# Second attention: later places for VectorE's moments, bias and division, an earlier one for GpSimd's root

## The diff under test

The order of instructions is altered on four engines. On ScalarE the exponentials of bank (0, 2) go ahead of the normalising of the experts' input. On TensorE the weighing of the last group's second half goes ahead of the transposes of that input. On VectorE the aggregation of the router norm's moments stands behind maximum (0, 2), its bias behind (1, 1), the moments of the next sequence's norm behind (1, 2), and the first division by the softmax sums behind (2, 3). On GpSimd the router norm's root stands ahead of the sum of the experts' two results. No instruction is added, taken away or changed in size.

```diff
 # act_attention, second attention
                     exp(EXPS, 0, 1)
                     values()
+                    exp(EXPS, 0, 2)
                     experts_input()
                     more(1)
-                    exp(EXPS, 0, 2)
                     part(1)
 # pe_attention
                     banks(1, 3)
+                    weigh(LAST, 3, 1)
                     input_columns()
                     more(1)
-                    weigh(LAST, 3, 1)
                     banks(2, 0)
 # dve_attention
                     t_stats(0)
                     maxima(0, 1)
-                    t_stats(1)
                     send_to(0)
                     maxima(0, 2)
                     send_to(1)
+                    t_stats(1)
                     maxima(0, 3)
                     send_to(2)
                     maxima(1, 0)
                     send_to(3)
                     more(1)
+                    maxima(1, 1)
                     t_stats(2)
-                    maxima(1, 1)
                     more(2)
+                    maxima(1, 2)
                     norms(-1)
-                    maxima(1, 2)
                     maxima(1, 3)
...
                     choose(2)
+                    maxima(2, 3)
                     normed(0)
-                    maxima(2, 3)
                     maxima(3, 0)
 # pool_attention
-                if COMBINE in on_ and li:
-                    pool_sum(pool, b[0], slot)
                 if li:
                     if RTE in on_:
                         pool_rstd(pool, TN, "t", V[RTE], sl[RTE])
+                    if COMBINE in on_:
+                        pool_sum(pool, b[0], slot)
```

## The computation

```python
x = x + attn_a(layernorm(x))   # 8 heads, causal, hd 16, output projection
x = x + ffn(layernorm(x))      # logits -> top 2 of 8 experts -> relu MLP 128-512-128 -> layernorm(tgt + sum)
x = x + attn_b(layernorm(x))   # 16 heads, hd 8, no mask, softmax over 256 keys, no output projection
x = x + ffn(layernorm(x))      # the same experts once more
```

## Baseline

| | |
|---|---|
| median of 3 runs | 967.17 us (965.33 to 972.08) |
| profiled execution | 961.79 us, span 960.0 us |
| TensorE matmuls busy, whole span | 792.3 us, 83% |
| VectorE busy | 618.7 us, 64% |
| ScalarE busy | 475.8 us, 50% |
| GpSimd busy | 452.1 us, 47% |
| stretch 580 to 600 us: TensorE, VectorE, ScalarE, GpSimd | 18.24, 17.32, 14.71, 11.90 us of 20 |

### One profiled run, no edit

How to read it: one execution, slowest core, us unless ns; L and a number is a source line. 1 busy time by engine, 2 the same in 40 slices (tenths; PEclk the granted TensorE clock), 3 DMA queues, 4 the chain that set the end, 5 groups by cost and what they waited for, 6 DMA issues and landing times.

```text
span 960.0 us, 20761 instructions
## 1 busy us (share of the span) xinstructions
PE 792.3 (83%) x6244; PEld 570.3 (59%) x6270; DVE 618.7 (64%) x2219; ACT 475.8 (50%) x1130; POOL 452.1 (47%) x581
## 2 busy tenths in 40 slices
PE   3789989987887999924899999999998779999920
PEld 1455666654776898922455555555553568999920
DVE  3556666673544566544888898888875455566657
ACT  3366666654222343312477777777767213343324
POOL 3013455444444476541333665755233545666643
PEclk9999999997977999965799999999998779999975
DMA  7544555524456777814534444444320647777754
GB/s 203 136 104 119 135 133 133 133 70 137 123 152 190 219 229 221 238 52 115 144 102 121 126 125 134 119 133 129 88 79 25 192 132 232 234 226 232 229 159 121
DMA packets 111663, 142.23 MB, mean 148 GB/s; under 512 B 14913, under 2 KB 90561, under 8 KB 108993
## 3 DMA queue, kind: packets, MB, share of 16 engines
q1 hardware_dynamic: 102480, 122.19, 46.2%
q0 software_dynamic: 9088, 18.89, 5.9%
HBM read 102.89 MB, written 36.66 MB: 145 GB/s over the span
## 4 chain that ended last, share of the span: by engine, by line
PE 56%; DVE 15%; issue 8%; DMA 6%; ACT 6%; SPq 4%; POOL 2%; another core or an unknown queue 2%; POOLq 0%; DVEq 0%; ACTq 0%
PE attn L1445 13%; PE attn L735 7%; PE score L1436 6%; PE max L1436 6%; PE max L701 6%; DVE mx L984 5%; PE score L677 5%; PE misc L771 3%; PE misc L743 2%; PE misc L801 2%; ACT prob L454 2%; DMA qst<-scr 2%; PE attn L1425 1%; ACT parts L471 1%
## 5 line engine op out<-in xcount | busy, mean ns | idle before, releaser
L984 DVE TENSOR_REDUCE mx<-max 128x2 f32<-128x512 f32 x352 | 236.9, 682 | 77.5 <-PE max L701 69.8
L454 ACT ACTIVATE prob<-score 128x512 f32<-128x512 f32 x352 | 206.5, 602 | 108.0 <-PE score L677 96.4
L1521 POOL DMA_INDIRECT ys<-yt,idw x156 | 150.8, 967 | 141.9 <-DVE yt L1496 114.4
L1268 POOL DMA_INDIRECT xs<-row,index x128 | 129.1, 1009 | 147.4 <-ACT prob L454 124.6
L1445 PE MATMUL attn<-wsl,prob 128*128 128x128 f32 x1248 | 164.5, 285 | 19.0 <-issue 10.9
L1445 PEld LDWEIGHTS attn<-wsl,prob 128*128 128x128 f32 x1248 | 153.8, 198 | 24.1 <-issue 13.6
L701 PE MATMUL max<-kst,qst 72*128 72x256 bf16 (+2 forms) x768 | 140.6, 273 | 20.2 <-DVE mx L984 12.1
L677 PE MATMUL score<-qst,kst 74*128 74x256 bf16 (+2 forms) x768 | 136.3, 267 | 3.4 <-DVE mparts L1114 1.5
L1461 ACT ACTIVATE prob<-score,wsl 128x256 f32<-128x256 f32 x78 | 37.0, 474 | 195.9 <-PE score L1436 165.3
L735 PE MATMUL attn<-prob,vaug 128*32 128x256 f32 (+1 forms) x1536 | 117.7, 379 | 1.6 <-issue 0.8
L701 PEld LDWEIGHTS max<-kst,qst 72*128 72x128 bf16 (+1 forms) x768 | 61.8, 100 | 80.0 <-issue 35.1
(11 more groups left out here) (145 smaller groups left out, 1174.9 us busy)
## 6 DMA issues: line engine op xcount, KB each, us to landing
wsl<-in_wall SPq DMA_DIRECT2D x78, 578.0 KB
scr<-parts SPq DMA_DIRECT2D x32, 384.0 KB, 3.0
qst<-scr SPq DMA_DIRECT2D x64, 192.0 KB
xt<-xs SPq DMA_DIRECT2D x78, 132.0 KB
kst<-scr SPq DMA_DIRECT2D x16, 576.0 KB
row<-row SPq DMA_DIRECT2D x32, 128.0 KB
yg<-ys SPq DMA_DIRECT2D x32, 128.0 KB, 2.9
kst<-scr SPq DMA_DIRECT2D x16, 192.0 KB
```

The costliest lines, as they stand in the source:

```text
L454: nc.scalar.activation(prob[:, g % 2, k, :], pS[(g * NB + k) % 2][:, :], ACT.Exp)\
L984: nc.vector.tensor_reduce(mx[:, sl[4], a:a + 2 * n - 1:2], pM[(g * NB + k) % 2][:, :].rearrange("p (h w) -> p h w", h=n), axis=AX.X, op=AL ...
L1268: nc.gpsimd.indirect_dma_start(out=xs, out_offset=bass.IndirectOffsetOnAxis(ap=index[:, slot, c, k:k + 1], axis=0), in_=row[:, slot, c, k, ...
L1521: nc.gpsimd.indirect_dma_start(out=ys, out_offset=bass.IndirectOffsetOnAxis(ap=idw[:, k, c, 0:1].bitcast(U32), axis=0), in_=yt[:, k, c, :] ...
```

## Measured

Slower: a run takes 0.63% more time than it did.

The changed kernel is slower: 972.16 us median of 37 runs (964.88 to 978.3) against 965.84 us of 37 runs of the kernel before, a ratio of 1.0063 with a 95% interval of 1.0043 to 1.0082. In a later comparison, all on one chip, it was 968.49 us against 966.57 us, ratio 1.0036 (1.0002 to 1.007). The runs of the changed kernel are spread over 13 us, those of the kernel before over 21 us. A ratio leaves out the runs over 1.5% above the fastest of their kernel, which in the first comparison are 6 of 37 of the kernel before and none of the changed one; with all runs counted the means are 967.15 and 971.59 us there (a ratio of 1.0046) and 966.76 and 968.73 us in the later comparison (1.0020).

What follows compares the result with a forecast made beforehand. The prediction took a loop of engines, not one engine, as the bound, with steps of 17.61 us. Three effects over some 14 steps gave 3 us gained to 2 lost, likeliest 1 gained: 966 us, between 960 and 971.

Steps and rivals of the forecast that it cites:

- the exchange with TensorE's weighing: Second effect: exponential (0,2) before the normalisations on ScalarE, weighing put in front on TensorE; 0.1 us gained to 0.15 lost per step.
- the forecast sum: The three effects over some 14 full steps: between 3 us gained and 2 us lost, likeliest 1 us gained.
- The division: First effect: first division behind maximum (2,3); TensorE's 0.34 us wait mostly moves to the ranks, 0 to 0.1 us gained per step.
- GpSimd's root: Third effect: router root before GpSimd's sum, with the later bias, saves VectorE about 0.25 us of waiting; 0 gained per step.

## Looking back

### Why the prediction was wrong

The prediction was 966 us, 1 us gained, and the kernel came out slower by 0.63%, 972.16 us. The chance of most weight, within 1% either way, held; the direction and the range to 971 us didn't.

- **The main cause.** The move that costs is ScalarE's: the exponential of bank (0, 2) ahead of the two normalisations. By itself, in the kernel before, it made the kernel 1.0123 times as long (1.0073 to 1.0174). With it alone undone in the changed kernel, the ratio fell from 1.0036 to 0.9994, in one comparison on one chip (the intervals overlap); there the steady step was 17.6 us instead of 17.86. It takes away what the other moves gain: the 15 steps between the first and the last transpose of maxima in the second attention would take some 255.5 us without it, by estimate, and take 258.10 to 259.15 with it, against 258.71 to 258.87 in the kernel before. That explains a kernel which gains nothing. That it is slower than the kernel before goes along with a lower granted clock, 0.910 against 0.915 on average, and why the clock is lower stays open (last point).
- **How it costs.** The rows' inputs were ready, the exponential's were not. ScalarE stood 0.56 us between the starts of the values' copy and of the exponential, where it had begun the rows after 0.25 us. It works through its list in order, so the rows and the exponential of bank (0, 3) behind them all came later. The Trainium skill (PSUM — Partial Sum Buffer, "Engine vs sequencer instructions") says the queues of ScalarE, VectorE and GpSimd are strict FIFO; the trace agrees, as the ready rows went behind the exponential in each step looked at.
- **The first step that failed: the size of that effect.** The prediction had seen that the scores come later than the rows' inputs, and priced the exchange with TensorE's weighing at 0.1 us gained to 0.15 us lost per step. It was 0.25 us lost: 17.86 us against 17.61. It had followed only the rows, and these it had nearly right: counted from the start of the scores of bank (0, 3), they ended at 1.12 us instead of 0.37, 0.75 us later, and a weighing covers 0.57 (from its start at 621.99 to the next matmul at 622.56). What it left out is the second reader: the next weighing needs the exponential of bank (0, 3), which stands behind the rows on ScalarE. That exponential ended at 2.09 us instead of 1.83, and the weighing began 0.13 us after it both times, 0.26 us later. This is the whole growth of the steady step, and TensorE's 0.22 us wait for the rows lies within it. Only in the later steps, where the wait for that exponential is down to 0.03 us, do the rows set the delay. The gain of up to 0.1 us was also not there to be had: in most steady steps TensorE had waited 0.04 us for the rows, and close to 0.2 us only in five others; with the exponential put back and the weighing left in front, the steady step was 17.6 us, as before.
- **The second step that failed: what lies outside the steps was put at nothing.** For the steps the forecast sum, 3 us gained to 2 lost, held: all 15 together came out between 0.8 us shorter and 0.4 us longer. That is luck, as a larger loss in the steady steps met a gain in the last ones that was not in the sum either. The measured time was 3.5 to 6 us above the kernel before, and some 3 us of that go along with a lower granted clock, for which the sum had no term.
- **What TensorE's move is worth.** Putting the weighing ahead of the transposes covers most of the delay: with ScalarE's move alone the attention's 15 steps took 267.21 us, with both 260.48 us, and 258.83 us before. With TensorE's move and without ScalarE's no wait for the rows was left.
- **The division was read rightly.** That the 0.34 us wait for the maximum of bank (2,3) would mostly turn into a longer wait at the ranks held in the steady steps: it vanished, the ranks' wait grew from 0.40 to 0.59 us, VectorE still waited 0.42 us for GpSimd's root (0.48 before), and with VectorE's and GpSimd's moves alone the steady steps stayed at 17.6 us. What was left out is the steps near the end, where these moves do gain: 1.67 us over the 15 steps, 1.3 of it in the last four. With that gain the whole change shows hardly a loss there in the traces: 259.15 and 258.10 us against 258.71 to 258.87 in three traces of the kernel before.
- **GpSimd's root** ahead of its sum did what was forecast: VectorE's waits for it went from 4.3 to 2.5 us between 480 and 700 us, and no steady step got shorter. It wasn't tried apart from VectorE's moves.
- **What stays open.** The 15 steps of the whole change balance within 1 us, and the time doesn't: 0.36 to 0.63% more are 3.5 to 6 us. The mean granted clock goes along: 0.915, 0.913 and 0.915 over 30, 29 and 11 runs of the kernel before, 0.910 and 0.911 over 39 and 12 runs of the changed kernel. In a line fitted over the runs of all kernels tried, a clock lower by 0.001 goes with some 0.65 us more, so 0.004 to 0.005 less go with some 3 us. With such a line through all runs of one comparison, the kernels stand apart at equal clock nearly as their 15 steps do. The whole change: 0.8 us less time (standard error 0.8), 0.7 us less in the steps. VectorE's and GpSimd's moves alone: 0.1 us more (0.8), 1.7 less in the steps. All but ScalarE's move: 3.8 us less (0.8), some 3.3 less in the steps. ScalarE's and TensorE's moves alone: 1.8 us more (0.9), 1.65 more in the steps. ScalarE's move alone, in another comparison: 8.6 us more (1.3), 8.4 more in the steps. So at equal clock each difference lies within 1.8 us of that in the steps, and the rest goes along with the lower clock. Every kernel with the change or a part of it, and without matmuls of no use, had a mean clock of 0.910 to 0.912. Such a line shows that time and clock go together, not which brings the other, and why the clock is lower wasn't found. VectorE's and GpSimd's moves alone gave 1.0053 (1.0016 to 1.0089), with medians only 1.1 us apart, though their 15 steps were 1.67 us shorter; that ratio isn't explained by the steps either. Matmuls of no use that took the fall of the clock right behind the last steps away in both kernels left them 0.0037 apart, with mean clocks of 0.920 and 0.918.

### What to carry to other kernels

Before an instruction is put ahead of another on an in-order engine, compare when the inputs of both are ready: an instruction that must wait 0.3 us ahead of one that needn't wait delays everything behind it by that, in each step. Follow the delayed engine to all its readers until one has slack, not only to the one that the change covers. And a wait taken from the busiest engine counts only if the loop that sets the step runs through it; here it reappeared at the ranks, as VectorE, on its way to them, still waited 0.42 us for GpSimd's root, which stands behind a send paced by ScalarE. Where the granted clock scatters from run to run, compare kernels at equal clock as well as by their medians.

### What the runs showed that was not expected

- Stages that the change doesn't touch scatter by 8 us between runs: the second attention's first maxima transpose stood between 465.68 and 473.78 us. The attention's own 15 steps repeat within 0.2 us between three traces of the kernel before (258.71, 258.83, 258.87) and within 1.05 us between two of the changed kernel (259.15, 258.10), so stretches of a trace tell more than its span.
- Behind the last full step of the attention, where TensorE waits 1.5 us and then 0.6 to 1.3 us, the granted clock fell to 1.2 GHz between the first wait and 0.3 us behind the second, and then stayed there for 6.8 to 23.9 us, though TensorE was busy for 90 to 100% of that time. Twelve matmuls of no use in these waits kept it at 2.4 GHz (0.97 and 1.00 granted over 24 us) and the mean clock over the runs was 0.920 and 0.918 with them, against 0.913 (kernel before, same comparison) and 0.911 (changed kernel, an earlier comparison) without.
- In one trace the clock fell for 6.8 us in the middle of the attention, with no TensorE wait over 0.61 us from 560 to 615 us, and a step took 20.11 us instead of 17.6.
